# Flamingo block on one Trainium2 core: routed gathers, softmax inverses and norms of the decoder layer, and the order of the expert passes

## The chip, the cores and the metric

The kernel runs on one core of one Trainium2 chip. The metric is the device time of one execution in microseconds. Each run below is one execution; times of several runs are given as their median.

## The reference

The input `x` holds 64 sequences of 128 tokens of width 128; the context holds 77 tokens for each sequence. Four blocks follow each other, each of the form `x = x + tanh(gate) * block(layernorm(x))`:

1. cross attention with one head: `softmax(relu(x W) * d . relu(c W)) c`;
2. a mixture of experts: a router takes the best two of 8 experts for each token, softmax weights divided by their sum, each expert `silu(x wg) * (x wu)` times `wd` with 176 hidden columns, and a shared expert with 352;
3. a decoder layer: a self attention in which the mask leaves only the diagonal (so it is a product with the value weights), a norm, a cross attention with 8 heads of width 16 over 77 keys, a norm, a feed-forward block of 512 hidden columns with relu, and a norm;
4. a feed-forward block with ternary weights, a convolution over three tokens and activations rounded to 8 bits.

Everything is held to float32 accuracy. The expert weights of a token are `1/(1+r)` and `r/(1+r)` with `r = exp(second logit - first logit)`.

## The kernel before

The 64 sequences are cut into 16 groups of 4 (`GB`), that is 512 tokens. `x` stays in SBUF as `X`. The engines run separate queues of instructions that wait for each other by semaphores, so the order of the work is the order in which each engine's function (`body`, `group`, `prep`, `post`, or the loop over `g`) calls its helpers: an engine that waits holds back everything behind it. PE multiplies and transposes, ACT copies out of PSUM and evaluates functions, DVE does reductions and sums, POOL does elementwise work without PSUM and issues the indirect DMAs, SP issues all other DMAs. There is a barrier between the stages.

**First expert pass** (stage at 115 to 385 us). For each of the 16 groups: norm of `X` (`moments` on DVE, `fold_pool` on POOL, `apply` on ACT), transposes, router logits, the best two experts and the places of the token's rows in a routed table (`pick`, `masks`, `ranks`, `places`, `weights` on DVE and PE), two scatters of 4 indirect DMAs each into the table in HBM (`scatter` on POOL), and the shared expert in three hidden blocks `j` (PE `up` and `down`, ACT `silu` and `upper`, DVE `mul` and `lower`). Products of float32 accuracy are made of an upper and a lower part. The second expert's weight needs `exp`, which POOL takes as a power (`second_exp`, L1233); DVE divides (`weights`, L1337). The helpers for group g+1 (logits, places, weights) and for group g+2 (norm) are called in the loop of group g. PE's loop ends with `up(g,2)`, `down(g,1)`, `down(g,2)`.

**Second expert pass** (385 to 615 us). 40 tiles of 512 routed rows; SP loads a tile, PE makes the gate, up and rest products (`tile_up`, `tile_rest`) and later `tile_down` and `tile_yT`, ACT copies the weights of the tile's expert (`tile_experts`) and evaluates, DVE forms the products, POOL the lower part of the hidden columns. A loop over 4 tiles is repeated.

**Decoder layer** (615 to 1338 us). In the loop of group g each engine also works on g+1 (`nxt`: first norm, self attention, keys and values, second norm, queries), g-1 (`prv`: the last of its four attention blocks, output projection, third norm, first feed-forward product) and g-2 (`pp`: second feed-forward product, last norm, residual into `X`). The routed results come from HBM: `add_routed` (L2154, called on L2204 to L2208 and in POOL's `group`) issues for each of two choices four indirect DMAs that gather 128 rows and add them into `X`; choice 1 waits until choice 0 has landed. In POOL's `group` they stand behind `probs(g, 0)`: eight in a row.

A norm is `norm_moments` on DVE (L207, statistics and six small instructions), `norm_pool` on POOL (L282: variance plus epsilon, power -0.5) and `norm_apply` on DVE (L225: four instructions of 128 columns). There are four norms in a group.

An attention block `b` is one sequence: `scores` (PE, two products of 308 columns against `kbd`, the keys laid out by heads with zeros between), `softmax_a` (DVE: maximum, subtract), `exps` (ACT), `softmax_b` (DVE: sum, reciprocal of 8 columns), `probs` (POOL: probabilities times inverse, 616 columns), `probsT` (PE: five transposes), `c_probsT` (ACT: two copies), `pv` (PE: five products against `vp`, the values laid out by heads). `c_ca` on ACT copies the result, `out_proj` multiplies. SP spreads keys and values over partitions with 8 and 12 DMAs a group (`spread`, `spread_values`).

In all engines but POOL the decoder's groups run as a hardware loop over pairs of groups, with the first pairs and the last one written out.

## Time and profile before

| what | value |
| --- | --- |
| median of 3 runs | 1566.06 us (1564.1 to 1566.18) |
| the profiled execution, its own time | 1566.6 us |
| its span, first to last instruction | 1564.8 us |
| mean granted TensorE clock | 0.861 of full |
| busy share: PE, DVE, POOL, ACT | 71%, 68%, 49%, 47% |

The trace is of one execution. A row by line gives the engine, the operation, what it writes and reads, how often, its busy time and mean duration, and the idle time of the engine ahead of it with what ended it ("issue" is idle time that no event of the profile explains). PE's work is listed as PE (matmul) and PEld (weight load); a float32 product appears as two matmuls. PEclk is the granted TensorE clock as a share of 2.4 GHz. A line can be a helper's: L231 is every norm on DVE.

### The profile page before, as it was taken

The numbers are of one execution on the slowest core, as the hardware profiler recorded it, in microseconds if no ns is written. First come the engines' busy times: TensorE is split into PE (matmuls) and PEld (weight loads), VectorE is DVE, ScalarE is ACT, GpSimd is POOL, SyncE is SP. The second block draws the span as 40 slices with busy tenths as digits, with TensorE's granted clock in tenths as the row PEclk, the third lists the DMA queues.
The fourth block names the chain that finished last, engine by engine and source line by source line (L and its number), as shares of the span: only waits on it lengthen the run. The fifth ranks groups of instructions, "written<-read, shape, count | busy, mean of one in ns | idle before, by whom it ended". The sixth has DMA issues, their size and how long they took to land. (4 is left out here: it accounts for less than half of the span.)

```text
span 1564.8 us, 22872 instructions
## 1 busy us (share of the span) xinstructions
PE 1112.1 (71%) x5986; PEld 847.7 (54%) x5986; DVE 1064.1 (68%) x3176; ACT 729.6 (47%) x1473; POOL 762.6 (49%) x760
## 2 busy tenths in 40 slices
PE   6875776776788876256766667776666886499997
PEld 4654554654566654135555545555555664377776
DVE  5976667565566664255676667777666877588886
ACT  4644454443777775022323233333222332488886
POOL 2216566664222223766677777777777653211110
PEclk9987788787999998567888888888888998699999
DMA  4463010103232332212111211111112100000000
GB/s 111 130 142 82 29 37 31 38 31 100 82 97 94 101 101 69 27 22 32 24 29 21 30 22 28 20 26 20 28 18 30 15 9 0 1 21 21 20 20 28
DMA packets 134436, 69.90 MB, mean 45 GB/s; under 512 B 63416, under 2 KB 120544, under 8 KB 134368
## 3 DMA queue, kind: packets, MB, share of 16 engines
q1 hardware_dynamic: 111840, 52.27, 13.1%
q0 software_dynamic: 22528, 16.86, 6.2%
q8 instruction: 27, 0.44, 0.1%
q14 instruction: 41, 0.34, 0.1%
HBM read 38.52 MB, written 25.51 MB: 41 GB/s over the span
## 5 line engine op out<-in xcount | busy, mean ns | idle before, releaser
L2159 POOL DMA_INDIRECT X<-routed_out,homes x128 | 201.3, 1572 | 46.1 <-issue 36.7
L231 DVE TENSOR_SCALAR c_n<-c_y,c_ln_mean,c_ln_rstd 128x128 f32<-128x128 f32 x192 | 107.7, 641 | 119.7 <-POOL c_ln_rstd L290 119.7
L1865 PE MATMUL c_psP<-ident,c_pn 128*128 128x128 f32 (+1 forms) x320 | 56.9, 318 | 162.7 <-POOL c_pn L2170 162.7
L1245 POOL DMA_INDIRECT routed_rows<-b_xnw,b_slots x128 | 125.5, 980 | 69.7 <-issue 62.8
L1865 PEld LDWEIGHTS c_psP<-ident,c_pn 128*128 128x128 f32 (+1 forms) x320 | 41.3, 158 | 187.2 <-issue 126.4
L1266 POOL TENSOR_TENSOR b_hl<-b_hf,b_hh 128x512 fp32r<-128x512 f32 x40 | 50.8, 1271 | 178.2 <-ACT b_hh L1171 178.2
L2170 POOL TENSOR_TENSOR c_pn<-c_pr,c_iv 128x616 f32<-128x616 f32 x64 | 83.2, 1300 | 78.7 <-issue 72.8
L1876 PE MATMUL c_psO<-c_pT,c_vp 128*128 128x128 f32 (+1 forms) x640 | 95.0, 301 | 9.6 <-ACT c_pT L2064 9.6
L1876 PEld LDWEIGHTS c_psO<-c_pT,c_vp 128*128 128x128 f32 (+1 forms) x640 | 88.1, 213 | 24.5 <-ACT c_pT L2064 16.9
L2061 ACT ACTIVATE c_pT<-c_psP 128x512 f32<-128x512 f32 x64 | 38.1, 595 | 130.0 <-PE c_psP L1865 130.0
L2032 ACT ACTIVATE c_kT<-c_bB,c_cols 128x308 f32<-128x308 f32 x16 | 8.3, 518 | 176.2 <-PE c_bB L1836 176.2
L2604 PE MATMUL d_psH<-d_wkh,d_xl 128*128 128x512 f32 x192 | 89.1, 464 | 0.0
L1854 PE MATMUL c_psS<-c_kbd,c_qT 128*128 128x308 f32 x256 | 81.4, 442 | 5.0 <-ACT c_qT L2090 3.2
L266 POOL TENSOR_TENSOR lnD_vareps<-lnD_var,eps_tile 128x4 f32<-128x4 f32 x16 | 5.9, 370 | 161.2 <-DVE lnD_var L256 161.2
L2339 DVE TENSOR_REDUCE c_sm<-c_pr 128x8 f32<-128x616 f32 x64 | 50.6, 790 | 39.2 <-ACT c_pr L2053 39.2
L2605 PE MATMUL d_psH<-d_wkl,d_xh 128*128 128x512 f32 x192 | 76.6, 399 | 0.0
L2606 PE MATMUL d_psH<-d_wkh,d_xh 128*128 128x512 f32 x192 | 76.4, 398 | 0.0
L1091 ACT ACTIVATE b_hh<-b_hf 128x512 fp32r<-128x512 f32 (+1 forms) x48 | 30.3, 630 | 97.7 <-DVE b_hf L1354 97.7
L946 PE MATMUL b_psY<-b_hl,b_dsh 128*128 128x512 f32 (+1 forms) x48 | 26.9, 560 | 67.5 <-DVE b_hl L1360 57.0
L1911 PE MATMUL c_bA<-c_l2T,c_hT 128*128 128x128 f32 x512 | 71.7, 301 | 0.8 <-ACT c_hT L2083 0.8
L1911 PEld LDWEIGHTS c_bA<-c_l2T,c_hT 128*128 128x128 f32 x512 | 68.9, 216 | 1.6 <-ACT c_hT L2083 1.6
L290 POOL TENSOR_TENSOR c_ln_rstd<-c_ln_vareps,half_neg 128x4 f32<-128x4 f32 x64 | 65.3, 1021 | 5.0
(383 smaller groups left out, 3619.5 us busy)
## 6 DMA issues: line engine op xcount, KB each, us to landing
b_xt<-routed_rows SPq DMA_DIRECT2D x40, 258.0 KB, 2.6
routed_out<-b_yw SPq DMA_DIRECT2D x40, 256.0 KB, 2.0
X<-in_x SPq DMA_DIRECT2D x16, 256.0 KB, 3.0
out_x<-X SPq DMA_DIRECT2D x16, 256.0 KB, 2.3
ctxs<-in_ctx SPq DMA_DIRECT2D x16, 154.0 KB
mski<-in_mask_BxS_if SPq DMA_DIRECT2D x16, 154.0 KB, 4.1
ctxv<-in_ctx SPq DMA_DIRECT2D x16, 154.0 KB
c_ctxs<-in_ctx SPq DMA_DIRECT2D x16, 154.0 KB
```

The lines of the kernel that those rows point to most:

```text
L231: i = v.tensor_scalar(dst(b), src(b), mean[:, slot, b:b + 1], rstd_t[:, slot, b:b + 1], ALU.subtract, ALU.mult)
L290: pool.tensor_tensor(rstd_t[:, slot, :], vareps[:, slot, :], half_neg[:, :], ALU.pow).then_inc(rstd, 1)
L1245: pool.indirect_dma_start(out=xs, out_offset=bass.IndirectOffsetOnAxis(ap=slots[:, c, g * GB + b:g * GB + b + 1], axis=0), in_=xnw[:, s, c ...
L1854: i = pe.matmul(psS[:, k, 0:HB], qT[:, slot, b * P:(b + 1) * P], kbd[:, slot, b, k * HB:(k + 1) * HB], start=True, stop=True)
L1865: i = pe.transpose(psP[0:chunk[c], k, (c % 4) * P:(c % 4 + 1) * P], pf[:, c * P:c * P + chunk[c]], ident[:, :])
L1876: i = pe.matmul(at(psO, b), vp[0:chunk[c], slot, b, c, :], pT[0:chunk[c], b % 2, c, :], start=(c == 0), stop=(c == NC - 1))
L1911: i = pe.matmul(at(bA, b), hT[:, f, b * P:(b + 1) * P], l2T[:, f, :], start=(f == 0), stop=(f == FT - 1))
L2159: pool.indirect_dma_start(out=X[:, b, :], out_offset=None, in_=ys, in_offset=bass.IndirectOffsetOnAxis(ap=homes[:, c, b:b + 1], axis=0), c ...
L2170: pool.tensor_tensor(pn[:, b % 2, :, :], pr[:, b % 2, :, :], iv[:, b % 2, :].unsqueeze(2).broadcast_to([P, H, M]), ALU.mult)\
L2604: pe.matmul(psH[b % 2][:, :], lo, wkh[:, k, :], start=False, stop=False)
L2605: pe.matmul(psH[b % 2][:, :], h, wkl[:, k, :], start=False, stop=False)
L2606: i = pe.matmul(psH[b % 2][:, :], h, wkh[:, k, :], start=False, stop=(k == TAPS - 1))
```

## The change

Decoder layer:

- `add_routed` on POOL becomes `fetch` and `sum_routed`: the indirect DMAs gather without adding into a new tile `yr`, POOL adds the two choices (512 columns), and a new `add_routed` on DVE adds the sum into `X`. The eight gathers of a group stand in three runs (4, 2, 2) between the norms, and they are for group g+2.
- `probs` goes. `probsT` transposes the exponentials as they are; `softmax_b` takes the reciprocal of the sums spread over 128 columns; PE transposes these inverses (`inverse_T`, four transposes a group), and DVE multiplies the value product by them (`normalise`). `c_ca` becomes `c_pv`.
- `scores` multiplies only the 64 partitions that hold the four heads in question, and `pv` makes two products of 64 output partitions for each of three chunks, so six instead of five; `probsT` has six transposes, and the two copies of `c_probsT` have 384 columns each.
- The norms become `lean_moments` (statistics and four `bn_aggr`), `lean_pool` (negated mean, variance plus epsilon, power, shift) and `lean_apply` on ACT (four instructions of 128 columns).
- The orders in the `group` functions of all engines change, `last` comes one group later, and the groups are written out without a loop.

First expert pass: the weights are `(1 ± tanh(d/2))/2`, with `Tanh` on ACT (`second_weight`) in place of `second_exp`; `down(g, 1)` and `down(g, 2)` come in the loop of g+1 on PE; the orders on ACT and DVE change, and `moments(g+2)` is now DVE's last helper but one of the loop of g. Second expert pass: `tile_x`, `tile_xh` and `tile_xl` of the next tile come first, `tile_y` and the transposes of a result are taken two tiles late on ACT.

```diff
...
+        def lean_pool(pool, g, slot, tiles, sems):
...
+            pool.tensor_scalar(negmean, mv[:, :, 0], -1.0, None, ALU.mult)
+            pool.tensor_tensor(vareps, mv[:, :, 1], eps_tile[:, :], ALU.add).then_inc(eps, 1)
+            pool.wait_ge(eps, g + 1)
+            pool.tensor_tensor(rstd_t, vareps, half_neg[:, :], ALU.pow).then_inc(rstd, 1)
+            pool.wait_ge(rstd, g + 1)
+            pool.tensor_tensor(shift_t, negmean, rstd_t, ALU.mult).then_inc(shift, 1)
...
+        def lean_apply(act, g, slot, src, dst, tiles, sems):
...
+            act.wait_ge(sems[4], g + 1)
+            for b in range(GB):
+                i = act.activation(dst(b), src(b), ACT.Identity, bias=shift_t[:, slot, b:b + 1],
+                                   scale=rstd_t[:, slot, b:b + 1])
...
+                        up(g, s, 0)
+                        if g >= 1:
+                            down(g - 1, 1)
                         if g + 1 < NG:
                             x_transposes(g + 1, 1 - s)
-                        up(g, s, 0)
+                        up(g, s, 1)
+                        if g >= 1:
+                            down(g - 1, 2)
                         if g + 1 < NG:
                             logits(g + 1, 1 - s)
-                        up(g, s, 1)
+                        up(g, s, 2)
                         if g >= 1:
                             y_back(g - 1)
                         down(g, 0)
                         if g + 1 < NG:
                             ranks(g + 1)
-                        up(g, s, 2)
-                        down(g, 1)
-                        down(g, 2)
+                    down(NG - 1, 1)
+                    down(NG - 1, 2)
...
+                        act.activation(ew2[:, :], dm[:, :], ACT.Tanh, scale=0.5).then_inc(e2_ready, 1)
...
+                        silu(g, 0)
+                        if g + 1 < NG:
+                            x_upper(g + 1, 1 - s)
+                        upper(g, 0)
+                        silu(g, 1)
                         if g >= 1:
                             y_copy(g - 1)
+                        upper(g, 1)
+                        silu(g, 2)
                         if g + 1 < NG:
-                            x_upper(g + 1, 1 - s)
-                        for j in range(ST):
-                            silu(g, j)
-                            upper(g, j)
+                            second_weight(g + 1)
+                        upper(g, 2)
                         if g + 2 < NG:
                             apply(g + 2, s)
                             copy_rows(g + 2, s)
...
+                        mul(g, 2)
+                        lower(g, 2)
                         if g >= 1:
                             add_y(g - 1)
                         if g + 1 < NG:
+                            weights(g + 1, 1 - s)
                             places(g + 1)
-                        mul(g, 2)
-                        lower(g, 2)
+                        if g + 2 < NG:
+                            moments(g + 2, s)
...
+                            half = slice(k * P // 2, (k + 1) * P // 2)
+                            i = pe.matmul(psS[:, k, 0:HB], qT[half, slot, b * P:(b + 1) * P],
+                                          kbd[half, slot, b, k * HB:(k + 1) * HB], start=True, stop=True)
...
+                            for k in range(2):
+                                i = pe.matmul(psO[k * DB:(k + 1) * DB, b * P:(b + 1) * P],
+                                              vp[0:chunk[c], slot, b, k, c, :], pT[0:chunk[c], b % 2, k, c, :],
+                                              start=(c == 0), stop=(c == NC - 1))
...
+                        v.reciprocal(iv[:, g % 2, b, :].rearrange("p (h d) -> p h d", h=H),
+                                     sm[:, b % 2, :].unsqueeze(2).broadcast_to([P, H, HD])).then_inc(inv_ready, 1)
...
+                        v.tensor_tensor(ca[:, slot, :], bB[:, :], ca[:, slot, :], ALU.mult).then_inc(ca_ready, 1)
...
                         if nxt is not None:
-                            norm_pool(pool, nxt, other, lns[0], sems[0])
-                        probs(g, 0)
-                        if g + 2 < NG:
-                            add_routed(1, g + 2)
-                        if g + 3 < NG:
-                            add_routed(0, g + 3)
+                            norm(0, nxt, other)
+                        if ahead is not None:
+                            fetch(0, ahead, 0)
+                            fetch(0, ahead, 1)
+                        if pp is not None and pp >= 1:
+                            last(pp - 1)
                         if prv is not None:
-                            norm_pool(pool, prv, other, lns[2], sems[2])
-                        probs(g, 1)
+                            norm(2, prv, other)
+                        if ahead is not None:
+                            fetch(1, ahead, 0)
+                        if nxt is not None:
+                            norm(1, nxt, other)
+                        if ahead is not None:
+                            fetch(1, ahead, 1)
                         if prv is not None:
                             residual2(prv)
-                        if nxt is not None:
-                            norm_pool(pool, nxt, other, lns[1], sems[1])
-                        probs(g, 2)
                         if pp is not None:
-                            norm_pool(pool, pp, slot, lns[3], sems[3])
+                            norm(3, pp, slot)
                         if nxt is not None:
                             residual1(nxt, other)
-                        probs(g, 3)
-                        if pp is not None:
-                            last(pp)
+                        if ahead is not None:
+                            sum_routed(ahead)
...
                     def body(q):
                         for i in range(4):
                             t = 4 * q + i
+                            if exists(t + 1):
+                                tile_xh(t + 1, (i + 1) % 4)
+                            if later(t, 2):
+                                tile_y(t - 2)
                             tile_silu(t)
                             if exists(t + 1):
                                 tile_experts(t + 1, (i + 1) % 4)
                             tile_upper(t, i)
-                            if exists(t + 1):
-                                tile_xh(t + 1, (i + 1) % 4)
                             tile_silu_rest(t)
                             tile_upper_rest(t, i)
-                            if later(t, 1):
-                                tile_y(t - 1)
...
```

## Rows read from the trace of the kernel before

**Rows 1.** Busy time by stage: stretch, its length, engines' busy us, PEclk, DMA share, GB/s

```profile
115.00:385.00 270.00, 189.34 (x769) 139.58 (x769) 176.43 (x757) 124.57 (x247) 171.54 (x206) 0.77 0.16 49
385.00:615.00 230.00, 178.00 (x880) 134.00 (x880) 148.68 (x247) 169.16 (x280) 50.84 (x40) 0.97 0.29 92
615.00:1338.00 723.00, 464.95 (x2608) 362.40 (x2608) 480.13 (x1198) 204.15 (x397) 490.42 (x422) 0.81 0.17 23
```

**Rows 2.** The same for two decoder groups, and for one that gathers nothing

```profile
1036.38:1119.04 82.66, 55.52 (x323) 43.16 (x322) 57.70 (x143) 24.41 (x50) 60.36 (x52) 0.86 0.18 24
1234.73:1265.85 31.12, 27.05 (x165) 21.28 (x163) 29.07 (x73) 12.53 (x26) 17.48 (x19) 0.95 0.09 12
```

**Rows 3.** POOL's instructions by line in those two groups: busy, mean ns, idle before

```profile
L2159 POOL DMA_INDIRECT X<-routed_out,homes x16 | 24.9, 1558 | 4.6 <-issue 4.6
L2170 POOL TENSOR_TENSOR c_pn<-c_pr,c_iv 128x616 f32<-128x616 f32 x8 | 10.5, 1314 | 9.3 <-issue 9.3
L290 POOL TENSOR_TENSOR c_ln_rstd<-c_ln_vareps,half_neg 128x4 f32<-128x4 f32 x8 | 8.2, 1021 | 0.6
L2199 POOL TENSOR_TENSOR c_o<-c_n,c_g 128x512 f32<-128x512 f32 x2 | 2.5, 1270 | 0.0
```

**Rows 4.** Waits by total in the decoder stage: us, times, longest

```profile
PE c_psP L1865 <- POOL c_pn L2170: 162.7, 37, 10.5
DVE c_n L231 <- POOL c_ln_rstd L290: 118.0, 15, 9.8
```

**Rows 5.** The scatters of the first expert pass: min/median/max ns, first and last start

```profile
L1245 POOL DMA_INDIRECT routed_rows<-b_xnw,b_slots x128: 957/962/1291, 130.2 to 378.0; - x128
```

**Rows 6.** POOL in order of time: one norm of the first expert pass

```profile
285.91 0.20 POOL L266 TENSOR_TENSOR lnB_vareps<-lnB_var,eps_tile 128x4 f32<-128x4 f32 x1 [2.12 <-DVE lnB_var L256]
287.27 0.20 POOL L270 TENSOR_TENSOR lnB_shift<-lnB_mean,lnB_rstd 128x4 f32<-128x4 f32 x1
```

**Rows 7.** DVE reciprocals of 8 and of 4 columns: min/median/max ns

```profile
L2343 DVE RECIPROCAL c_iv<-c_sm x64: 202/203/204, 683.6 to 1294.2; 128x8 f32<-128x8 f32 x64
...
L1341 DVE RECIPROCAL b_rd<-b_den x16: 177/177/179, 128.7 to 365.4; 128x4 f32<-128x4 f32 x16
```

**Rows 8.** PE by line in the group that gathers nothing

```profile
L1876 PE MATMUL c_psO<-c_pT,c_vp 128*128 128x128 f32 (+1 forms) x45 | 6.2, 283 | 0.8 <-ACT c_pT L2064 0.8
L1865 PE MATMUL c_psP<-ident,c_pn 128*128 128x128 f32 (+1 forms) x20 | 3.0, 281 | 2.7 <-POOL c_pn L2170 2.7
```

**Rows 9.** Granted clock in a gathering stretch without products, and just after it

```profile
1095.20:1105.50 10.30, 0.00 (x0) 0.00 (x0) 1.13 (x2) 0.00 (x0) 8.93 (x8) 0.72 0.27 32
1105.50:1113.00 7.50, 6.89 (x23) 5.31 (x24) 6.48 (x20) 2.27 (x5) 4.97 (x5) 0.50 0.07 13
```

**Rows 10.** ACT: the query copies of the first and the last group (16 in all)

```profile
677.15 0.69 ACT L2090 ACTIVATE c_qT<-c_bB,c_bq 128x512 f32<-128x512 f32 x1 [2.17 <-PE c_bB L1845]
...
1265.85 0.68 ACT L2090 ACTIVATE c_qT<-c_bB,c_bq 128x512 f32<-128x512 f32 x1
```

**Rows 11.** ACT: the first decoder copy after the set-up

```profile
661.77 0.60 ACT L2018 ACTIVATE c_xT<-c_bB 128x512 f32<-128x512 f32 x1 [39.95 <-DVEq L2307]
```

**Rows 12.** ACT, first expert pass: result copies of its first and fifteenth tile

```profile
148.50 0.69 ACT L1097 ACTIVATE b_ysb<-b_psY,gates 128x512 f32<-128x512 f32 x1
...
371.83 0.69 ACT L1097 ACTIVATE b_ysb<-b_psY,gates 128x512 f32<-128x512 f32 x1 [2.52 <-PE b_psY L948]
```

**Rows 13.** ACT at the end of one tile of the first expert pass

```profile
273.18 1.63 ACT L277 ACTIVATE b_xnw<-X,lnB_shift,lnB_rstd 128x128 f32<-128x128 f32 x4
274.84 0.63 ACT L1071 ACTIVATE b_xnw<-b_xnw 128x512 f32<-128x512 f32 x1
```

**Rows 14.** Second expert pass, waits by total: us, times, longest

```profile
ACT b_hx L1175 <- DVE b_hf L1508: 46.5, 40, 1.2
```

**Rows 15.** DVE's product that this wait ends on

```profile
L1508 DVE TENSOR_TENSOR b_hf<-b_psG,b_sg x40: 692/694/694, 399.0 to 607.3; 48x512 f32<-48x512 f32 x40
```

**Rows 16.** ACT: the first table load of the expert passes

```profile
129.14 1.28 ACT L1084 ACT_TABLE_LOAD   x1
```

More of the change, by code:

```diff
@@ L279, in fold_apply, with lean_sems, lean_tiles, lean_moments @@
             i.then_inc(sems[6], 1)
+        def lean_sems(tag):
+            return [sem(f"{tag}_{what}") for what in ("stats", "moments", "eps", "rstd", "shift", "normed")]
+        def lean_tiles(stack, tag):
+            return (sb(stack, f"{tag}_stats", [P, 2, GB, 6]), sb(stack, f"{tag}_mv", [P, 2, GB, 2]),
+                    sb(stack, f"{tag}_vareps", [P, 2, GB]), sb(stack, f"{tag}_rstd", [P, 2, GB]),
+                    sb(stack, f"{tag}_shift", [P, 2, GB]), sb(stack, f"{tag}_negmean", [P, 2, GB]))
+        def lean_moments(v, g, slot, src, tiles, sems):
+            stt, mv = tiles[0], tiles[1]
+            for b in range(GB):
+                i = v.bn_stats(stt[:, slot, b, :], src(b))
+            i.then_inc(sems[0], 1)
+            v.wait_ge(sems[0], g + 1)
+            for b in range(GB):
+                i = v.bn_aggr(mv[:, slot, b, :], stt[:, slot, b, :])
+            i.then_inc(sems[1], 1)
+        def lean_pool(pool, g, slot, tiles, sems):
+            _, mv, vareps, rstd_t, shift_t, negmean = (t[:, slot] for t in tiles)
+            _, moments, eps, rstd, shift, normed = sems
+            pool.wait_ge(moments, g + 1)
+            if g >= 2:
+                pool.wait_ge(normed, g - 1)
+            pool.tensor_scalar(negmean, mv[:, :, 0], -1.0, None, ALU.mult)
[5 more added lines that the diff above has]
+        def lean_apply(act, g, slot, src, dst, tiles, sems):
+            rstd_t, shift_t = tiles[3], tiles[4]
+            act.wait_ge(sems[4], g + 1)
+            for b in range(GB):
+                i = act.activation(dst(b), src(b), ACT.Identity, bias=shift_t[:, slot, b:b + 1],
+                                   scale=rstd_t[:, slot, b:b + 1])
+            i.then_inc(sems[5], 1)
         def norm_pool(pool, g, slot, tiles, sems):
@@ L1585, in flamingo_gated @@
             HB = HM // 2
-            NC = -(-HM // P)
-            assert NC == 5
-            chunk = [min(P, HM - c * P) for c in range(NC)]
+            NC = -(-HB // P)
+            CH = -(-HB // NC)
+            assert NC == 3 and CH > P // 2
+            chunk = [min(CH, HB - c * CH) for c in range(NC)]
+            DB = D // 2
             PIECES = []
@@ L1647, in flamingo_gated @@
             o3 = sb(st, "c_o3", [P, GB, D])
-            lns = [norm_tiles(st, f"c_ln{i}") for i in range(4)]
+            lns = [lean_tiles(st, f"c_ln{i}") for i in range(4)]
             psS = st.enter_context(nc.psum_tensor("c_psS", [P, 2, 512], F32))
@@ L1668, in flamingo_gated @@
             vp_loaded = [sem("c_vp_loaded_even"), sem("c_vp_loaded_odd")]
-            sems = [norm_sems(f"c_ln{i}") for i in range(4)]
+            sems = [lean_sems(f"c_ln{i}") for i in range(4)]
             n0_ready, n1_ready, n2_ready, n3_ready = (s[-1] for s in sems)
@@ L1694, in flamingo_gated @@
             x_ready = sem("c_x_ready")
[L1695 removed]
+            got = [sem("c_routed_even"), sem("c_routed_odd")]
             def over_groups(eng, prep, group, post):
[L1700 to L1709 removed]
+                prep(0)
+                for g in range(NG):
+                    group(g, g % 2, g + 1 if g + 1 < NG else None, g - 1 if g >= 1 else None,
+                          g - 2 if g >= 2 else None, g // 2)
                 post()
@@ L1759, in work @@
                             spread_values(2 * ahead, 0)
-                    over_pairs(sp, PAIRS, prepare, work)
+                    prepare(0)
+                    for p in range(PAIRS):
+                        work(p, p + 1 if p + 1 < PAIRS else None)
                 @block.tensor
@@ L1885, in out_proj @@
                             pe.wait_ge(q_ready, g + 2)
+                        for b in range(GB):
+                            i = pe.transpose(at(bB, b), iv[:, slot, b, :],
+                                             ident[:, :])
+                        i.then_inc(ivT_done, 1)
+                    def out_proj(g, slot):
+                        pe.wait_ge(ca_ready, g + 1)
                         for b in range(GB):
@@ L1933, in group @@
                             pv(prv, GB - 1, other)
+                            inverse_T(prv, other)
                         if pp is not None:
@@ L2248, in post @@
+                        norm(2, NG - 1, 1)
+                        norm(3, NG - 2, 0)
                         residual2(NG - 1)
                         last(NG - 2)
-                        norm_pool(pool, NG - 1, 1, lns[3], sems[3])
+                        norm(3, NG - 1, 1)
                         last(NG - 1)
-                    prep(0)
-                    for g in range(NG):
-                        group(g, g % 2, g + 1 if g + 1 < NG else None, g - 1 if g >= 1 else None,
-                              g - 2 if g >= 2 else None, g // 2)
@@ L2257, in _ @@
-                    post()
+                    over_groups(pool, prep, group, post)
                 @block.vector
@@ L2399, in group @@
                             second_sum(prv, other)
+                            moments2(prv, other)
                         softmax_a(g, 1)
-                        if prv is not None:
-                            moments2(prv, other)
                         softmax_b(g, 1)
```

320 lines of the change are left out of this document (164 added, 156 removed).

## The prediction

> **What bounds it now.** I read the stages first: the decoder layer takes 723 of 1564.8 us, the first expert pass 270, the second 230 [rows 1]; the change leaves the other two alone. In the decoder no engine is full, so I looked at steady groups. A group lasts 41.3 us (82.66 for two) and the granted clock is 0.86 in it; a late group that gathers nothing lasts 31.1 at 0.95 [rows 2]. What fills the difference is POOL: eight gathers cost 8 x (1.56 + 0.29) = 14.8 us in a row, the four probability products 5.3, the norms' powers 4.1, and each sum of 512 columns 1.27 [rows 3]. The waits say that others hang on this queue: PE's transposes wait 163 us for POOL's probabilities, DVE's norms 118 us for POOL's rstd, about 9.5 us each time, which is a norm standing behind the eight gathers [rows 4]. Behind such a hole PE has no product for 10.3 us, and then runs 7.5 us at a granted clock of 0.50, the 1.2 GHz level [rows 9]. So POOL's queue sets the decoder's period. In the first expert pass a tile lasts (371.83 - 148.50) / 14 = 15.95 us [rows 12], and in the second one 230 / 40 = 5.75 with the ends [rows 1].
>
> **Decoder loop.** I cost the new queue of POOL. Gathers without the addition are not in the trace. The nearest rows are the scatters, also 128 rows of some 512 bytes without an addition: 0.96 us [rows 5] and 0.29 between two [rows 3], so 8 x 1.26 = 10.1 us; the other bound is today's 14.8. I take the scatter. A norm is 1.56 us from the start of its first sum to the end of its shift [rows 6]; the negated mean adds one such small instruction, 0.20, and a hand-off 0.08, so 1.84, and four make 7.4. Seven sums of 512 columns (two residuals and the last norm, two each, and the sum of the choices) cost 7 x 1.35 with their gap: 9.4. The probabilities are gone. Together 26.9.
>
> Round the queue there is a loop that can't be hidden: the sum of the choices is POOL's last step of a group, DVE's addition into X must follow (512 columns, 0.69 like [rows 15]), then DVE's statistics (about 1.6, an estimate: four 0.28 and the small ones), and only then POOL's first norm of the next group. With hand-offs that is 2.4 us in which POOL idles: 29.3. I add 1.7 for norms that come before their statistics are ready, and take **31 us**; 28 and 36 are the bounds (no such wait and no negated mean; gathers at today's price).
>
> The other engines fit below that. DVE loses its norm products (12 + 4 a group) but its reciprocal grows from 8 to 128 columns: from 4 to 8 columns it grows by 25 ns [rows 7], so 6.3 ns a column and about 0.95 us at 128, an estimate; four of them add 3.0. The bound below is 1 ns a column, 0.3 us. Its busy time of 29.07 in the group without gathers [rows 2] gains these 3.0 and one addition of 0.69 [rows 15] and loses the norms' sixteen products of 128 columns; by my estimate it comes out at 25 to 28. PE has 27.05 us in the group without gathers [rows 2]; six transposes for five add 3.0 / 5 = 0.6, the inverses' transposes about 0.65, and six half products for five whole ones 6.2 / 5 = 1.2 if two halves do not overlap [rows 8]: 29.5; if they overlap, the value products fall by 2.5 instead: 25.8. ACT takes over the norms, 4 x 1.63 [rows 13], on 24.41 / 2 = 12.2 [rows 2]: 19. It waits for POOL's shift each time, and what is queued behind that wait are the copies for PE; by my walk through the queues it comes round in 30 us. SP's 20 DMAs a group stay. All this is near 31, so a wait may add up anywhere; that is in the range.
>
> The 15 steps from the first query copy to the last are 588.7 us [rows 10]. New: 13 x 31, the first, without older groups in it, 26, the last, without gathers, 27: 456. **-133.** The set-up issues 20 gathers at 1.85 ahead of the first norm, 37 us; now 16 at 1.26, 20, and then a sum and an addition, 2; the first copy at 661.77 waits for what follows [rows 11]: **-14.** The end gains POOL's products in the last group and pays the inverses, the shift and ACT's slower norms: **-2.**
>
> **First expert pass.** PE no longer ends its tile by waiting for its own hidden block, and a power of four columns, 8.2 / 8 = 1.02 us [rows 3], leaves POOL. But the norm of g+2 moves: its statistics become DVE's last step of tile g, while ACT still has `apply(g+2)` at the end of tile g, ahead of `silu(g+1,0)`. Today it starts at once, 1.63 us, and the row copy takes 0.63 [rows 13]. Now ACT stands there until DVE has run through the tile and POOL has made the shift, and DVE can't start the next tile's first product until ACT's silu. So one tile is a closed chain: DVE 176.43 / 16 = 11.0 [rows 1], a wait of 0.8 for the last upper part, POOL's norm 1.6 + 0.1 [rows 6], apply and copy 2.2, silu and hand-offs 0.7: 16.4, no less than today's 15.95. And PE's transposes of g+2 wait for the same apply, so PE idles some 6 us in each tile; by [rows 9], the nearest, it then restarts at 1.2 GHz. Its way from there to the logits (nine products of 512 columns at 0.43 us and a dozen small ones) is 6.3 us instead of 3.1, ahead of DVE's `pick` and the 8.5 us of DVE left after it: 6.3 + 8.5 + 0.8 + 1.7 + 1.65 = 18.9. Between 16.4 and 18.9 I take 18.0, nearer to the low clock; 14 tiles have it: 14 x 2.05 = **+29.**
>
> **Second expert pass.** ACT is its fullest engine, 169 of 230 us [rows 1], and waits 46.5 / 40 = 1.16 us a tile for DVE's rest product, since DVE has two other steps ahead of it [rows 14]. With the next tile's steps moved forward that wait falls to the product and a hand-off, 0.69 + 0.08 [rows 15]: 40 x 0.39 = **-15** (0 if DVE is still late).
>
> **Sum.** 1566.6 (the profiled execution's own time, 0.5 above the median, so it stands for it) - 133 - 14 - 2 + 29 - 15 = 1431.6, so **1432 us**.
>
> **The rivals.**
> (a) The gathers cost on POOL what they do now: the addition is done by the DMA engines, and POOL's price is all in preparing 128 rows. For it: 1.56 against 0.96 is also gather against scatter. Against it: both write 128 row addresses. 0.6 x 8 x 13.5 = +64: 1496.
> (b) PE becomes the decoder's bound. The half products switch the array's shape some 16 times a group (four score and four value blocks, in and out). The trace has no such product; the Trainium skill, "TensorEngine Tiling (Array Packing)", Key Properties, says that changing the tiling mode drains the engine, and that different tiles run in parallel. No row shows either. What a refill may cost I estimate from the products themselves: one lasts 283 ns by itself, but 45 take 6.2 us, 138 ns each, when they follow one another [rows 8]; the difference is 0.15 us. 16 x 0.15 = 2.4 on 29.5, and some 2 of waits: 34 in place of 31, 15 groups: +45, 1477. If halves overlap instead, PE gets shorter and POOL remains the bound, so the time stays.
> (c) `Tanh` and `Silu` evict each other on ACT. The first Silu loads a table, 1.28 us [rows 16], although the gates' Tanh ran in stage one. Two loads in each of 16 tiles: +41, 1473. The Trainium skill, "ScalarE: Activation LUTs", Table sets, lists tanh in the sets of exp and of sigmoid and does not say what stands beside silu; a function in several sets may well be in that one.
> (d) The first expert pass does get shorter, because PE's clock holds and ACT's wait is hidden: 14.5 us a tile, -20 instead of +29: 1383.
> (e) Slower than before: the half products leave PE at 1.2 GHz all through the decoder, and its 27 us become 54; +23 on 14 groups: 1754. It decides once the period passes 31 + 135 / 14 = 40.6 us, that is at a mean granted clock below 0.67. Against it: the group in which PE was busy for 27 of 31 us had 0.95 [rows 2], and the second expert pass 0.97 [rows 1].
>
> **Chances.** My forecast 0.60, (a) 0.12, (b) 0.11, (c) 0.04, (d) 0.09, (e) 0.04. The forecast's own range is 1390 to 1475 (28 to 34 us a group, 16.4 to 18.9 a tile). 0.2% is about what a measurement of this kernel can tell from no change. All but (e) are faster, and a mix of (a), (b) and (c) still is; 0.95, 0.01 within, 0.04 slower. The range 1380 to 1505 leaves out (e) and the far ends of (a) and (d).
>
> **What would show it.** Right: gathers of about 0.96 us in three runs, query copies some 31 us apart, PE's waits for POOL gone from the top, ACT waiting in the first expert pass for `lnB_shift`, and PE's clock there below 0.77. Wrong: gathers still at 1.5; query copies 34 us apart with PE never idle; a table load in each tile of the first pass; the result copies there closer than 15.9 us.

## The result, and the profile after the change

The changed kernel takes **1402.12 us** (median of 4 runs, 1399.64 to 1402.83), the kernel before 1565.08 beside it: a ratio of 0.8956, 95% interval 0.8941 to 0.8972, so 163 us less. The forecast was 1432, with a range from 1380 to 1505. The direction and the mechanism came out; two terms of the sum, the decoder's steps and the first expert pass, were too pessimistic.

The same windows by stage as [rows 1], of the changed kernel (length; busy us of PE, PEld, DVE, ACT and POOL with their counts; granted clock, DMA share, GB/s): first expert pass, second, decoder.

```profile
115.00:404.00 289.00, 171.94 (x773) 130.43 (x773) 176.45 (x734) 126.38 (x265) 157.31 (x189) 0.77 0.16 49
404.00:615.00 211.00, 180.68 (x876) 131.74 (x876) 139.18 (x240) 167.51 (x278) 51.64 (x40) 0.97 0.31 96
615.00:1174.00 559.00, 429.39 (x2864) 303.02 (x2864) 375.01 (x910) 305.34 (x653) 385.57 (x503) 0.89 0.15 30
```

The first pass has got longer, the second shorter, and the decoder has lost 163 us. The bounds of a window cut a stage only roughly, so I take marks from the two traces. The second pass's first copy of its rows starts at 402.6 us, before at 391.7: the first pass costs 10.9 us more. The decoder begins 0.9 us earlier (615.8 for 616.7): the second pass has won 11.8. Inside the decoder the query copies are the mark; of the changed kernel, they are these (shortest, median and longest ns; first and last start), and before they are in [rows 10]:

```profile
L2179 ACT ACTIVATE c_qT<-c_bB,c_bq x16: 687/687/687, 662.0 to 1106.6; 128x512 f32<-128x512 f32 x16
```

The first copy comes 46.1 us after the decoder's start, before 60.4: 14.3 less. The 15 steps to the last take 444.7 us, before 588.7: 144.0 less. The rest, to the last stage's first instruction, takes 68.2, before 72.6: 4.4 less. With the two passes: -14.3 - 144.0 - 4.4 + 10.9 - 11.8 = -163.6.

**The decoder's group.** The windows of two groups, which answer to the first of [rows 2], and of the last group, in which nothing is gathered:

```profile
865.59:925.77 60.18, 51.44 (x353) 36.63 (x352) 43.61 (x109) 37.12 (x80) 47.43 (x64) 0.94 0.17 34
1076.86:1106.63 29.77, 25.60 (x177) 18.17 (x176) 21.81 (x55) 18.63 (x41) 16.82 (x24) 0.94 0.08 11
```

A group lasts 30.1 us in place of 41.3, at a granted clock of 0.94 for 0.86. POOL's instructions by line in the two groups (count, busy us, mean ns of one; idle time before them and what ended it), as in [rows 3]:

```profile
L2262 POOL DMA_INDIRECT c_yr<-routed_out,homes x16 | 15.9, 995 | 6.1 <-issue 6.1
L310 POOL TENSOR_TENSOR c_ln_rstd<-c_ln_vareps,half_neg 128x4 f32<-128x4 f32 x8 | 8.3, 1041 | 0.6
L2291 POOL TENSOR_TENSOR c_r<-c_r,c_r2b 128x512 f32<-128x512 f32 x2 | 3.2, 1617 | 0.2
L2298 POOL TENSOR_TENSOR c_o<-c_n,c_g 128x512 f32<-128x512 f32 x2 | 2.6, 1284 | 0.0
L2270 POOL TENSOR_TENSOR c_yr<-c_yr 128x512 f32<-128x512 f32 x2 | 2.5, 1268 | 0.0
L307 POOL TENSOR_SCALAR c_ln_negmean<-c_ln_mv 128x4 f32<-128x4 f32 x8 | 1.8, 230 | 4.7 <-DVE c_ln_mv L297 4.7
```

The eight gathers of a group cost (15.9 + 6.1) / 2 = 11.0 us with their gaps, before (24.9 + 4.6) / 2 = 14.8. But the larger part of the gain lies elsewhere: the probability products had (10.5 + 9.3) / 2 = 9.9 us of the queue, 5.3 of work and 4.7 of idle time just ahead of them [rows 3]. The profile has no event for this idle time, but all 47 such pauses of the decoder end 0.13 to 0.15 us after the end of one of DVE's reciprocals. So POOL stood there for the inverses, as in the kernel before here:

```profile
1086.09 0.20 DVE L2343 RECIPROCAL c_iv<-c_sm 128x8 f32<-128x8 f32 x1
...
1086.43 1.67 POOL L2170 TENSOR_TENSOR c_pn<-c_pr,c_iv 128x616 f32<-128x616 f32 x1 [2.32 <-issue]
```

The two make 13.7; the sum of the choices, 1.3, and the negated mean, 0.9, take 2.2 of it back. This split is read from POOL's queue; no run made one of the two changes without the other. What is left of POOL's waits for DVE's statistics is 4.7 us in the two groups: 2.13 at the first norm of each, and 0.42 at the third norm that POOL takes in one of them. The 2.13 are the loop that the prediction saw.

What PE waited for in [rows 4] is gone from the top; the decoder's longest waits are now POOL's, for the statistics, ACT's, for the scores less their maximum, and DVE's, for the sum of the choices, of which 25.2 are one wait in the set-up (us in total, times, longest):

```profile
POOL c_ln_negmean L307 <- DVE c_ln_mv L297: 95.0, 32, 11.6
ACT c_pr L2120 <- DVE c_sc L2429: 69.0, 50, 3.7
DVE X L2373 <- POOL c_yr L2270: 57.5, 14, 25.2
```

**The first expert pass.** Its result copies run from 150.79 to 373.27 us in 13 steps of 17.1, before 15.95 [rows 12]. The waits by total, and below them one tile in order of time (start, us, engine, line; idle time before it):

```profile
PE b_psT L934 <- ACT b_xnw L277: 92.6, 15, 6.3
ACT b_xnw L277 <- POOL lnB_shift L270: 84.0, 16, 5.9
POOL lnB_vareps L266 <- DVE lnB_var L256: 64.9, 14, 5.2
```

```profile
244.03 0.86 DVE L246 BATCH_NORM_STATS2 lnB_stats<-X 128x6 f32<-128x128 f32 x4
...
245.47 0.16 DVE L256 SCALAR_TENSOR_TENSOR lnB_var<-lnB_sums,lnB_diff 128x4 f32<-128x4 f32 x1
245.72 0.19 POOL L266 TENSOR_TENSOR lnB_vareps<-lnB_var,eps_tile 128x4 f32<-128x4 f32 x1 [5.07 <-DVE lnB_var L256]
...
247.41 1.65 ACT L277 ACTIVATE b_xnw<-X,lnB_shift,lnB_rstd 128x128 f32<-128x128 f32 x4 [5.88 <-POOL lnB_shift L270]
...
249.10 1.11 PE L934 MATMUL b_psT<-ident,b_xnw 128*128 128x128 f32 x4 [6.30 <-ACT b_xnw L277]
...
254.47 0.19 DVE L1337 COPY b_lgs<-b_psL 128x32 f32<-128x32 f32 x1
```

The statistics, DVE's last step of the tile, start the chain; POOL, ACT and PE stand in turn until it reaches them, 5.1, 5.9 and 6.3 us. It is closed: 245.63 to 249.06 for norm and apply, 249.10 to 254.47 to the logits, and the same statistics of the next tile end 17.1 us after those of this one. The granted clock in the pause, just after it, and further on (columns as above):

```profile
244.00:249.10 5.10, 0.00 (x0) 0.00 (x0) 1.53 (x10) 1.66 (x5) 2.47 (x4) 0.71 0.00 0
249.10:253.10 4.00, 4.00 (x12) 3.32 (x13) 2.14 (x6) 3.47 (x9) 2.99 (x4) 0.51 0.15 50
253.10:256.00 2.90, 2.90 (x20) 2.38 (x19) 2.72 (x17) 2.45 (x5) 2.29 (x3) 1.00 0.20 68
```

After the pause PE runs at 0.51, the 1.2 GHz level, for 4.0 us, and then at 1.00, the 2.4 GHz level.

### The profile page after: what moved, and what is told of

The parts are those of the page before. It is cut to its first block and busy times, and to the rows that moved or that the text cites. A ratio compares the mean times of both kernels' runs of the same rounds, so it can differ in the third digit from the quotient of the medians.

```text
span 1401.1 us, 22844 instructions
## 1 busy us (share of the span) xinstructions
PE 1061.6 (76%) x6242; PEld 776.9 (55%) x6242; DVE 949.3 (68%) x2858; ACT 830.7 (59%) x1745; POOL 644.2 (46%) x824
## 5 line engine op out<-in xcount | busy, mean ns | idle before, releaser
L2262 POOL DMA_INDIRECT c_yr<-routed_out,homes x128 | 126.4, 988 | 59.7 <-issue 49.2
L2128 ACT ACTIVATE c_pT<-c_psP 103x384 f32<-103x384 f32 x128 | 55.2, 480 | 56.6 <-PE c_psP L1918 56.0
L2120 ACT ACTIVATE c_pr<-c_sc 128x616 f32<-128x616 f32 x64 | 45.8, 716 | 69.0 <-DVE c_sc L2429 69.0
L319 ACT ACTIVATE c_n<-c_y,c_ln_shift,c_ln_rstd 128x128 f32<-128x128 f32 x192 | 78.7, 485 | 11.2 <-POOL c_ln_shift L312 11.2
L277 ACT ACTIVATE b_xnw<-X,lnB_shift,lnB_rstd 128x128 f32<-128x128 f32 x64 | 26.3, 482 | 84.0 <-POOL lnB_shift L270 84.0
L2755 ACT ACTIVATE d_hz<-d_sl,d_big,d_hsc 128x512 f32<-128x512 f32 x64 | 51.9, 811 | 26.4 <-DVE d_hsc L2875 26.4
L1558 DVE TENSOR_TENSOR b_hf<-b_psG,b_sg 48x512 f32<-48x512 f32 x40 | 27.7, 693 | 56.9 <-ACT b_sg L1222 56.9
L2424 DVE TENSOR_REDUCE c_mx<-c_psS 128x8 f32<-128x616 f32 x64 | 49.8, 778 | 23.8 <-PE c_psS L1905 23.6
L1930 PE MATMUL c_psO<-c_pT,c_vp 103*64 103x128 f32 (+1 forms) x768 | 58.2, 288 | 5.9 <-DMA c_vp<-c_vs 3.9
L2440 DVE RECIPROCAL c_iv<-c_sm 128x128 f32<-128x128 f32 x64 | 61.0, 953 | 2.2
```

What stands on the lines that cost most here:

```text
L319: i = act.activation(dst(b), src(b), ACT.Identity, bias=shift_t[:, slot, b:b + 1], scale=rstd_t[:, slot, b:b + 1])
L1930: i = pe.matmul(psO[k * DB:(k + 1) * DB, b * P:(b + 1) * P], vp[0:chunk[c], slot, b, k, c, :], pT[0:chunk[c], b % 2, k, c, :], start=(c == ...
L2128: act.activation(pT[0:CH, b % 2, k, :, :].rearrange("p c t -> p (c t)"), psP[0:CH, k, 0:NC * P], ACT.Copy).then_inc(tp_ready, 1)
L2262: pool.indirect_dma_start(out=yr[:, g % 2, c, b, :], out_offset=None, in_=ys, in_offset=bass.IndirectOffsetOnAxis(ap=homes[:, c, g * GB + ...
L2440: v.reciprocal(iv[:, g % 2, b, :].rearrange("p (h d) -> p h d", h=H), sm[:, b % 2, :].unsqueeze(2).broadcast_to([P, H, HD])).then_inc(inv_ ...
L2755: act.activation(hz[:, b, :], sl[:, b, :], ACT.Identity, bias=big[:, 0:1], scale=hsc[:, b:b + 1]).then_inc(hz_ready, 1)
```

## The experiments

**The three parts by themselves.** Each part of the diff was put alone on the kernel before. The decoder's:

```diff
...
-            lns = [norm_tiles(st, f"c_ln{i}") for i in range(4)]
+            lns = [lean_tiles(st, f"c_ln{i}") for i in range(4)]
...
-                over_pairs(eng, PAIRS, prepare, work, peeled=2)
+                prep(0)
...
```

> The decoder's part of the change alone, with both expert passes as before. Theory: the parts do not touch one another, since barriers stand between the stages, and the decoder gives what the query copies and its ends show in the changed kernel, 144 + 14 + 4.5 = 163 us: 1402 us, the whole gain. Rival: the expert passes' new orders carry part of it (the table of homes or the weights ready earlier), then this kernel keeps well under 160 us of it. The copies should again lie about 29.7 us apart.

1403.65 us, ratio 0.8968 (0.8949 to 0.8986): 161.5 less. The decoder carries the gain, and its query copies lie 29.6 us apart here too (665.03 to 1108.58). The rival falls. The first pass's:

```diff
...
-                        if g + 2 < NG:
-                            moments(g + 2, s)
-                        if g + 1 < NG:
-                            weights(g + 1, 1 - s)
...
+                            weights(g + 1, 1 - s)
                             places(g + 1)
-                        mul(g, 2)
-                        lower(g, 2)
+                        if g + 2 < NG:
+                            moments(g + 2, s)
...
```

> The first expert pass's part of the change alone. Theory: its tiles take 17.1 us in place of 15.95 while a norm of g+2 is still to come, less is lost at the two last tiles, and the next pass starts 10.9 us later: 1565 + 11 = 1576 us. The second pass's part is then worth 12 us, the rest of the sum. Rival: the first pass gives its loss back to the second through the later start of the transfers: within 3 us of 1565.

1578.88 us, ratio 1.0091 (1.0075 to 1.0108): 13.8 more. The loss is real, and nothing gives it back; in this run's trace the second pass's first copy starts 10.0 us later than before (401.7 us), and the rest of the 13.8 lies behind it. The second pass's:

```diff
...
                             t = 4 * q + i
-                            tile_hidden(t, i)
                             if exists(t + 1):
                                 tile_xl(t + 1, (i + 1) % 4)
+                            tile_hidden(t, i)
                             tile_hidden_rest(t)
...
```

> The second expert pass's part of the change alone, all else as before. Theory: by the two other parts' runs (the decoder alone 161.5 less, the first pass alone 13.8 more, all three 163) it is worth some 15 us: 1550; ACT's wait for the rest product falls from 1.16 to about 0.8 us a tile, and ACT remains its fullest engine. Rival: it is worth nothing by itself, because the gain in the full change came from the tables and weights of the first pass: 1565.

1553.29 us, ratio 0.9913 (0.9900 to 0.9927): 13.5 less. ACT's wait, in the changed kernel and with this part alone, against 46.5 in [rows 14]:

```profile
ACT b_hx L1232 <- DVE b_hf L1558: 33.2, 40, 0.8
```

```profile
ACT b_hx L1175 <- DVE b_hf L1511: 33.1, 40, 0.8
```

The wait falls by 13.4 us, the time by 13.5. The three parts add up: -161.5 + 13.8 - 13.5 = -161.2, measured together -163.

**What sets the decoder's group.** The gathers of groups 2 to 15 were left out:

```diff
                         if g >= 2:
-                            pool.wait_ge(yr_ready, g - 1)
-                            pool.wait_ge(xr_ready, g - 1)
+                            return
...
-                        pool.wait_ge(got[s], 16 * 2 * GB * (g // 2 + 1))
+                        if g >= 2:
+                            pool.wait_ge(xr_ready, g - 1)
+                        pool.wait_ge(got[s], 16 * 2 * GB)
```

> The changed kernel without the decoder's gathers of groups 2 to 15 (the routed rows of these groups are left out; sums and additions run on whatever the buffer holds). Theory A, POOL's queue alone sets the group, as the prediction has it: 10.2 us leave the queue, the period falls from 29.7 to PE's bound of 26: 13 x 3.7 = 48 less, about 1354. Theory B, a second ring of the same length closes through DVE, POOL's last norm, the first residual, the sum and the addition into X, as the last group shows, which gathers nothing and takes 29.8 us all the same: the period stays near 29.7, and the time within 12 us of 1402.

1371.97 us: 30 less. The period in the middle is 27.4 (the copies from 855.86 to 1047.76 are seven steps of 27.41). Neither theory has it. POOL now has plenty of time: it waits 219.0 us for DVE's statistics,

```profile
POOL c_ln_negmean L307 <- DVE c_ln_mv L297: 219.0, 62, 13.3
```

so POOL had set the period, as theory A says; but after 2.4 of the 10 us something else sets it. B's ring does not stand by itself: the last group's 29.8 begin with 2.4 us in which DVE waits for a sum that the group before, with its gathers, had made late. What makes the 27.4 no run tried. In the middle of this run no engine is full, at a granted clock of 1.00 (columns as in the windows above):

```profile
883.27:910.68 27.41, 23.93 (x177) 16.78 (x176) 21.80 (x55) 18.68 (x40) 15.59 (x24) 1.00 0.09 12
```

Followed back in the trace from wait to wait, from the query copy at 938.10 us, the same chain returns after each 27.4 us: 15.3 of them lie in PE, 6.9 in ACT and 5.2 in DVE, hand-offs counted in, and none in POOL. By this reading, which no run tested, three engines that wait for each other bind here, and neither one queue nor theory B's ring.

Two products more on POOL, ahead of the second residual, written to tiles that nothing reads any more:

```diff
+                        pool.tensor_tensor(l1n[:, :, :], n2[:, :, :], bcast(rows_bc[:, G2, :]), ALU.mult)
+                        pool.tensor_tensor(l2n[:, :].rearrange("p (b d) -> p b d", b=GB), n2[:, :, :],
+                                           bcast(rows_bc[:, G2, :]), ALU.mult)
                         pool.tensor_tensor(r2[:, :, :], n2[:, :, :], bcast(rows_bc[:, G2, :]), ALU.mult)\
```

> The changed kernel with two more products of 512 columns on POOL in each group, ahead of the second residual, written to tiles that nothing reads any more. Theory: POOL's queue sets the group, so both count in full: 2 x 1.35 = 2.7 us in some 14 groups, +38, 1440. Rival: the ring through DVE, which without the gathers gave 27.4 us, is what sets it, and POOL has 2 us of room: +10 at most, 1412.

1435.60 us: 33.5 more, against 38 and 10. The copies:

```profile
L2179 ACT ACTIVATE c_qT<-c_bB,c_bq x16: 687/687/687, 663.3 to 1139.6; 128x512 f32<-128x512 f32 x16
```

476.3 us for 444.7: what is added to POOL's queue counts nearly in full. The two runs together show that POOL's queue, with the loop in it, is the bound, and that the next one stands only 2.4 us below.

Then the loop in which POOL idles. The sum of the choices was put two steps earlier:

```diff
                             residual2(prv)
+                        if ahead is not None:
+                            sum_routed(ahead)
                         if pp is not None:
                             norm(3, pp, slot)
                         if nxt is not None:
                             residual1(nxt, other)
-                        if ahead is not None:
-                            sum_routed(ahead)
```

> The changed kernel with POOL's sum of the two routed rows two steps earlier in its group: after the second residual, ahead of the last norm and the first residual, instead of last. Theory: the sum is what closes POOL's queue into a loop (sum, addition into X, statistics, first norm of the next group), in which POOL idles 2.1 us a group; with the sum early this idle time goes, the period falls from 29.7 to POOL's queue alone, 27.6, and 14 groups give 29 us: 1373. Rival: POOL now stands at the sum for the last gather to land, about 2 us, and nothing is won: 1395 to 1405.

1379.53 us, ratio to the kernel before 0.8807 (0.8787 to 0.8828): 22.6 less than the changed kernel. The copies now take 423.1 us in place of 444.7, 28.2 a step, and POOL's wait for the statistics falls from 95.0 us to

```profile
POOL c_ln_negmean L307 <- DVE c_ln_mv L297: 64.9, 23, 10.2
```

The loop was real, but it gave 1.4 us a group and not 2.1. The wait itself is nearly gone: in eleven groups from 746 to 1057 us POOL waits at most 0.3 us at its first norm. What comes in its place is work that takes longer. DVE's addition into X now runs beside POOL's steps, and the step beside it is the slower for it:

```profile
886.90 0.78 POOL L312 TENSOR_TENSOR c_ln_shift<-c_ln_negmean,c_ln_rstd 128x4 f32<-128x4 f32 x1
887.00 0.63 DVE L2373 TENSOR_TENSOR X<-X,c_yr 128x512 f32<-128x512 f32 x1
```

The shift takes 0.20 us elsewhere. That is so in six of the eleven groups; in four others it is the first residual's addition, 1.60 us for 1.27.

**What sets the first pass's tile.** One line of DVE's order moved back:

```diff
                         mul(g, 1)
+                        if g + 2 < NG:
+                            moments(g + 2, s)
                         if g + 1 < NG:
                             pick(g + 1)
...
                             places(g + 1)
-                        if g + 2 < NG:
-                            moments(g + 2, s)
                         if g < E:
```

> The changed kernel, with one line moved: DVE's statistics for tile g+2 stand after its second product (where they stood before) and not last in the tile. Theory: the tile is a closed chain of DVE's whole tile, POOL's norm, ACT's apply and the next silu; with the statistics early the norm is ready long before ACT comes to it, PE does not idle 6.3 us and keeps its clock, and a tile takes some 13 us, DVE's 11.0 of work and 2 of hand-offs: 14 x 4 = 56 us less, about 1346. Rival 1: POOL's eight scatters, 10 us in a row, hold the norm up just as long: 1390 to 1405. Rival 2: the tiles only go back to 15.95 as before: 14 x 1.15 = 16 less, 1386.

1358.94 us, ratio to the kernel before 0.8682 (0.8667 to 0.8696): 43.2 less than the changed kernel by one line. In the stretch from 150.08 to 317.57 us a tile takes 167.49 / 12 = 14.0 us. ACT's wait for the shift, 84.0 in sixteen tiles of the changed kernel, is here in twelve

```profile
ACT b_xnw L277 <- POOL lnB_shift L270: 15.4, 9, 2.5
```

So the place of the statistics was the whole loss of the first pass, and more: the other edits there are worth a tile of 14.0 in place of 15.95. Which of them gives it no run shows. The theory's 13 was not reached. Both edits together:

```diff
...
                         mul(g, 1)
+                        if g + 2 < NG:
+                            moments(g + 2, s)
...
+                        if ahead is not None:
+                            sum_routed(ahead)
                         if pp is not None:
                             norm(3, pp, slot)
...
```

> The early sum and DVE's early statistics of the first expert pass together. Theory: they sit in stages that a barrier divides, so the gains add up: 43 (measured for the second alone) + 29 = 72 less, 1330. Rival: the early sum wins nothing, and this kernel stays at 1359.

1334.31 us, ratio 0.8524 (0.8500 to 0.8548): 67.8 less than the changed kernel, 43.2 + 22.6 = 65.8 by the runs apart. They add up.

The rest of the tile was looked for in POOL's scatters. First the norm was put between them:

```diff
                     for g in range(NG):
                         s = g % 2
+                        scatter(g, s, 0)
                         if g + 2 < NG:
                             fold_pool(pool, g + 2, s, ln, lnB)
-                        if g + 1 < NG:
-                            scatter(g + 1, 1 - s)
+                        scatter(g, s, 1)
...
```

> As the run with both edits, and in the first expert pass POOL's norm of tile g+2 stands between the four scatters of the first choice and the four of the second, not behind all eight. Theory: with the early statistics a tile takes 14.0 us because POOL's queue is full (scatters 8 x 1.26, norm 1.6, and its waits) and ACT waits 1.8 us a tile for the shift; with the norm earlier that wait goes, the tile falls to about 13, and 14 tiles give 14 us: 1316. Rival: POOL's queue is full either way, and the order changes nothing: 1330.

1369.81 us, a miss: 35.5 more than with both edits alone. A wait took the place of the one removed (from 151.45 to 318 us):

```profile
POOL lnB_vareps L266 <- DVE lnB_var L256: 42.4, 10, 4.9
ACT b_xnw L277 <- DMA routed_rows<-b_xnw,b_slots: 41.6, 10, 4.4
```

POOL stands at the norm for the statistics, 4.2 us a tile, with the second four scatters queued behind it; and ACT can't write the rows of tile g+2 until those scatters of tile g, which read the same buffer, have landed. Then ACT's apply was put behind the next tile's first silu:

```diff
                         silu(g, 0)
+                        if g >= 1 and g + 1 < NG:
+                            apply(g + 1, 1 - s)
+                        upper(g, 0)
                         if g + 1 < NG:
                             x_upper(g + 1, 1 - s)
-                        upper(g, 0)
...
                         upper(g, 2)
-                        if g + 2 < NG:
-                            apply(g + 2, s)
-                            copy_rows(g + 2, s)
...
                         mul(g, 0)
+                        if g + 2 < NG:
+                            moments(g + 2, s)
+                        lower(g, 0)
                         if g + 1 < NG:
                             x_lower(g + 1, 1 - s)
...
```

> As the run with both edits, and in the first expert pass ACT applies the norm of tile g+1 after the first silu of tile g, not at the end of tile g-1 ahead of that silu; DVE's statistics stand before its first lower part, to fill the time. Theory: with the early statistics a tile still takes 14.0 us because ACT comes to the apply before POOL, full with eight scatters, has made the shift (1.8 us a tile), and the next silu stands behind it; half a tile later the shift is there, the silu no longer waits, and the tile falls towards DVE's 11.0 of work and its hand-offs, 12.5 to 13: 14 to 20 us less, about 1317. Rival: PE's transposes now wait for the apply within the tile, and what ACT wins PE loses: 1330 or more.

1331.88 us, ratio 0.8505 (0.8489 to 0.8522): the fastest of these kernels, but the two intervals overlap, so no gain can be claimed over the run with both edits. POOL's lines between 200 and 290 us suggest why:

```profile
L1297 POOL DMA_INDIRECT routed_rows<-b_xnw,b_slots x54 | 55.1, 1020 | 24.7 <-issue 16.0 <-DVE b_slots L1384 8.6
L268 POOL TENSOR_TENSOR lnB_rstd<-lnB_vareps,half_neg 128x4 f32<-128x4 f32 x6 | 6.2, 1041 | 0.5
```

Scatters 55.1, their gaps 16.0, waits for the addresses 8.6 and some 10 for the norms fill the 90 us. So POOL's queue is all but full here: in each tile some 12 us of work, above DVE's 11.0, and 8.6 / 7 = 1.2 of waiting for DVE's addresses. That it sets this tile is read from the queue; no run took work out of it.

## Why the forecast came out as it did

**POOL's queue sets the decoder's period: right.** The terms were 10.1 for the gathers, 7.4 for the norms and 9.4 for the sums; measured in a group are 11.0, 7.3 (8.3, 1.8 and twice 1.6 by two, with their gaps) and 9.3. That the scatter was the nearest row for a gather without addition held: 948 ns in the median, 0.96 taken. The queue makes 27.6, forecast 26.9; the loop 2.13, forecast 2.4. The prediction's "about 9.5 us each time" for DVE's waits misread [rows 4]: 118.0 us in 15 waits are 7.9 each, and 9.8 is the longest. No term of the sum hangs on it.

**The 1.7 us for norms that come too early: wrong.** In the ten groups from 777 to 1077 us POOL waits 2.13 us at its first norm, at the others never over 0.42. 13 groups take 29.8 and not 31, the first 27.3 (26 forecast), the last 29.8 (27 forecast; it starts with the wait that the group before left): 15.4 - 1.3 - 2.8 = 11.3 us better than the term of -133.

**The engines below it: right, with one too dear.** The reciprocal's extrapolation from 4 and 8 columns [rows 7] gave 0.95 us at 128; it takes 953 ns:

```profile
L2440 DVE RECIPROCAL c_iv<-c_sm x64: 952/953/955, 667.5 to 1130.9; 128x128 f32<-128x128 f32 x64
```

ACT is busy 18.6 us a group (19 forecast). DVE is busy 21.8, below the 25 to 28 estimated. Of PE's two values, 29.5 and 25.8, the lower came: it is busy 51.44 / 2 = 25.7. Its value products in the two groups of the changed kernel:

```profile
L1930 PE MATMUL c_psO<-c_pT,c_vp 103*64 103x128 f32 (+1 forms) x96 | 7.0, 281 | 0.2
```

48 of them take 3.5 us a group, 73 ns each in a stream, where 45 of the old ones took 6.2, 138 ns each [rows 8]: two halves cost about what one whole product did, which is the forecast's lower value. That the sum is met to 0.1 us is luck in part: it left out the scores, whose half products took PE from 4.9 to 3.6 us a group, and the lines that the sum did not name took about as much more between them. With PE busy for 25.7 of 30.1 us, rival (b) is gone. The Trainium skill, "TensorEngine Tiling (Array Packing)", Key Properties, says that different tiles can execute in parallel. The trace agrees: two halves start within 0.01 us of each other, such a pair every 0.11 us, as often as one whole matmul before. What a change of the tiling mode costs by itself no run here shows. (a) is gone with the gathers' 948 ns, (e) with the granted clock of 0.94. (c) did not come: ACT loads a table once in the two expert passes, as before. Nor did (d): the first pass got 10.9 us longer. With the statistics early its tile did fall to 14.0 us, where (d) has 14.5.

**Set-up and end.** -14 and -2 were forecast, -14.3 and -4.4 came; why the end won 2.4 more stays open.

**The first expert pass: the mechanism right, its size too large.** The failing term is the tile of 18.0, taken between 16.4 and 18.9, "nearer to the low clock". The upper sum's links were 6.3, 8.5, 0.8, 1.7 and 1.65. The timeline has 5.4 from the apply's end to the logits, 8.2 from there to the statistics' end, then 3.5 for norm, apply and a hand-off: 17.1. PE's low clock lasted 4.0 us and not the whole way, and the 0.8 for the last upper part is not on this chain. The first 13 steps cost 222.5 - 206.8 = 15.7 us, not 29. The second thing left out was the end: the last two steps, in which no norm is made any more, take 9.2 us each, 8.7 less together than the old ones (16.5 and 10.7); ahead of the first copy and behind the last another 4.0 are lost. 15.7 - 8.7 + 4.0 = 11.0. What was forecast to show it did (ACT stands for the shift), but the granted clock of the stage is 0.77 as before, and not below it.

**The second expert pass.** -15 forecast; -11.8 in the full change by the marks, -13.5 alone. ACT's wait fell to 33.2 / 40 = 0.83 a tile, forecast 0.77. The prediction calls ACT the fullest engine of this pass; by [rows 1] PE is, 178.0 us against 169.2. The term rests on the wait alone.

Altogether: -163.6 in place of -135.0 (1431.6 against 1566.6), of which the first pass makes 18, the decoder's steps 11 and its end 2, less 3 for the second pass.

## What to carry to other kernels

Add up the queue of the engine that issues the transfers, with its gaps and the idle time ahead of each step: here four products of 1.3 us had cost 9.9 us a group, nearly half of it in waits for another engine, and the transfers that caught the eye gave 3.8. When a bound goes, ask at once for the next: it stood 2.4 us below, so that leaving the gathers out altogether would have won only 30 us more. And a step that starts a chain over three engines (statistics, norm, apply) belongs where the chain has time to run, not at the end of its engine's tile: one line's place was worth 43 us.

## What was not expected of the hardware

After a pause of 6.3 us in each tile of the first pass PE was granted 0.51 for 4.0 us and then 1.00, while [rows 9] shows 0.50 for 7.5 us after a pause of 10.3. The forecast's upper sum took the low level for the whole way.

The second residual's addition on POOL takes 1617 ns in the two groups, where the other additions and products of the same 512 columns take 1262 to 1284. The trace shows what goes with it: DVE's addition of the last norm's result into X, with both operands in SBUF, runs beside it.

```profile
891.10 0.66 DVE L2476 TENSOR_TENSOR X<-X,c_o 128x512 f32<-128x512 f32 x1
891.27 1.61 POOL L2291 TENSOR_TENSOR c_r<-c_r,c_r2b 128x512 f32<-128x512 f32 x1
```

Ten of the sixteen additions overlap it, by 0.48 to 0.53 us, and take 1601 to 1656 ns; the six that do not take 1262 to 1272. In the run without the gathers none overlaps it, and all sixteen take 1264 to 1273. In four groups DVE's addition is the one that takes longer, 1.9 us for 0.66: there it starts together with POOL's product ahead of that addition. The longer steps beside DVE's addition in the run with the early sum look like the same thing. No run was aimed at it.
